# Other cuts of the weight loads in a fused feed-forward and attention kernel

## The edit

The feed-forward weights come in one transfer instead of two (96 KB and 256 KB), and `route`, `base` and `center` wait for it. The rotary weights of heads 0 to 7 come in one transfer instead of two of four heads; those of heads 8 to 15 stay one. The output weights come in two transfers of eight heads instead of one of 2 MB, and `wvo` waits for the half that it reads. The order of the loads, the queues and all computation stay.

```diff
--- before.py
+++ after.py
@@ -232,12 +232,13 @@
 
         x_loaded, gains_loaded = sem("x_loaded"), sem("gains_loaded")
         ident_loaded, tables_loaded = sem("ident_loaded"), sem("tables_loaded")
-        route_w_loaded, base_w_loaded, lora_loaded, qkv_w_loaded = sem("route_w_loaded"), sem("base_w_loaded"), sem("lora_loaded"), sem("qkv_w_loaded")
+        fw_loaded, lora_loaded, qkv_w_loaded = sem("fw_loaded"), sem("lora_loaded"), sem("qkv_w_loaded")
         wk_loaded = sem("wk_loaded")
 
         qb_nope_loaded = [sem(f"qb_nope_loaded{n}") for n in range(len(LOADS))]
-        rotary_loaded = [sem(f"rotary_loaded{n}") for n in range(len(LOADS))]
-        wv_loaded, wo_loaded, stored = sem("wv_loaded"), sem("wo_loaded"), sem("stored")
+        rotary_loaded = [sem(f"rotary_loaded{n}") for n in range(2)]
+        wv_loaded, stored = sem("wv_loaded"), sem("stored")
+        wo_loaded = [sem(f"wo_loaded{n}") for n in range(2)]
         pool_consts, pads_ready = sem("pool_consts"), sem("pads_ready")
         center_psum, centered = sem("center_psum"), sem("centered")
         gdiag_ready, gqs_psum, gqs_ready = sem("gdiag_ready"), sem("gqs_psum"), sem("gqs_ready")
@@ -293,19 +294,18 @@
 
             load(x_sb[:], x, x_loaded)
             load(consts[:, 0:C_MASK], consts_in[:, 0:C_MASK], ident_loaded)
-            load(fw[:, :, 0:RA], ffn_w[:, :, 0:RA], route_w_loaded)
-            load(fw[:, :, RA:FW], ffn_w[:, :, RA:FW], base_w_loaded)
+            load(fw[:], ffn_w, fw_loaded)
             load(qkv_wt[:], qkv_w, qkv_w_loaded)
             load(qb_nope[:, 0:4], qb_nope_in[:, 0:4], qb_nope_loaded[0])
             load(wk_raw[:], wk, wk_loaded)
-            load(rotary_raw[:, :, 0:4], rotary_in[:, :, 0:4], rotary_loaded[0])
-            load(rotary_raw[:, :, 4:8], rotary_in[:, :, 4:8], rotary_loaded[1])
+            load(rotary_raw[:, :, 0:8], rotary_in[:, :, 0:8], rotary_loaded[0])
             load(consts[:, C_MASK:C_ALL], consts_in[:, C_MASK:C_ALL], tables_loaded)
             load(qb_nope[:, 4:8], qb_nope_in[:, 4:8], qb_nope_loaded[1])
             load(qb_nope[:, 8:16], qb_nope_in[:, 8:16], qb_nope_loaded[2])
-            load(rotary_raw[:, :, 8:16], rotary_in[:, :, 8:16], rotary_loaded[2])
+            load(rotary_raw[:, :, 8:16], rotary_in[:, :, 8:16], rotary_loaded[1])
             load(wv_raw[:], wv, wv_loaded)
-            load(wo_t[:], wo_t_in, wo_loaded)
+            load(wo_t[:, 0:8], wo_t_in[:, 0:8], wo_loaded[0])
+            load(wo_t[:, 8:16], wo_t_in[:, 8:16], wo_loaded[1])
             for t in range(NT):
                 sp.wait_ge(out_ready, t + 1)
                 sp.dma_start(out[:, t, :], out_sb[:, t, :]).then_inc(stored, 16)
@@ -425,7 +425,7 @@
 
             def rotary_high(c):
                 heads = chunk_heads(c)
-                act.wait_ge(rotary_loaded[load_of(c)], 16)
+                act.wait_ge(rotary_loaded[c // 2], 16)
                 nc.scalar.copy(wq_hi[:, :, heads, KL:KD], rotary_raw[:, :, heads, :]).then_inc(rotary_hi, 1)
 
             def wvo_high(i):
@@ -776,8 +776,7 @@
                     pe.wait_ge(qkv_w_loaded, 16)
                     pe.wait_ge(gqs_ready, 1)
                 else:
-                    pe.wait_ge(base_w_loaded, 16)
-                    pe.wait_ge(route_w_loaded, 16)
+                    pe.wait_ge(fw_loaded, 16)
                     pe.wait_ge(centered, 1)
                 w = fw if i else qkv_wt
                 cols = w.shape[2]
@@ -870,7 +869,7 @@
             def wvo(i):
 
                 pe.wait_ge(wv_loaded, 16)
-                pe.wait_ge(wo_loaded, 16)
+                pe.wait_ge(wo_loaded[i // 2], 16)
                 if i < 2:
                     pe.wait_ge(keyT_ready, i + 1)
                 else:
```

## The program it belongs to

```python
def ffn(x):      # base weight, plus low-rank part gated by the 8 largest of 64 router values
    top_v, top_i = top_k(repeat(sigmoid(x @ router_W.T), 2) + biases, 8)
    gating = scattered(top_v, top_i) / top_v.sum(-1) * 8
    return x @ base_W.T + 2.0 * ((x @ A.T) * gating) @ B.T

def attn(x):
    q = rmsnorm(x @ w_qa.T, g_qa) @ w_qb.T             # 16 heads of 128 + 64 rotary
    kv = rmsnorm((x @ w_kva.T)[:, :64], g_kva) @ w_kvb.T   # keys 128, values 128 a head
    k_pe = rope((x @ w_kva.T)[:, 64:])                 # one rotary key for all heads
    p = softmax(causal(concat(q_nope, rope(q_pe)) @ concat(k_nope, k_pe).T * 192 ** -0.5))
    return (p @ v) @ w_o.T

x = x + 0.5 * ffn(layernorm(x))
x = x + attn(layernorm(x))
x = x + 0.5 * ffn(layernorm(x))
```

## Where the time went without the edit

| quantity | value |
|---|---|
| median time of 3 executions | 80.15 us (79.78 to 80.32) |
| profiled execution, span of the slowest core | 78.1 us (cores 76.1 to 78.1) |
| busy share TensorE / VectorE / ScalarE / GpSimd | 91% / 67% / 60% / 34% |
| granted TensorE clock, mean of the slowest core | 1.000 |
| large load queue: packets, MB | 3088, 7.31 |
| issues: feed-forward weights x2 / query-key-value weights / rotary x2 | from 1.63 / 2.93 / 4.54 us |
| issue of the output weights, and their landing after it | 12.38 us, 18.1 us |
| first and second rotary transfer, landing after issue | median 9.8 us |
| first matmul that reads the output weights | 33.56 us |
| ScalarE copy that scales chunk 0 | 20.45 us |

### Profiler output for the unedited kernel

One profiled execution on the slowest core, in us unless ns is written; L12 is line 12 of the kernel. 1 busy time (PEld: TensorE's weight loads), 2 busy tenths in 40 slices (PEclk: granted clock), 3 DMA queues, 4 the chain that ended last, 5 costly groups with the idle time before them and its releaser, 6 DMA issues.

```text
span 78.1 us, 1858 instructions; the slowest of 8 cores (76.1 to 78.1 us)
## 1 busy us (share of the span) xinstructions
PE 71.5 (91%) x610; PEld 59.1 (76%) x610; DVE 52.1 (67%) x228; ACT 47.0 (60%) x140; POOL 26.4 (34%) x52
## 2 busy tenths in 40 slices
PE   4999899999999899899999999999999999978930
PEld 4987665867778787659898779799988997948610
DVE  0091896658999066372858999999969669653830
ACT  6103411565657755885999999995988685512010
POOL 5045000599767977517330305300005200004000
PEclk9999999999999999999999999999999999999999
DMA  1779987999999820000000000000000000000011
GB/s 22 208 138 278 280 193 134 301 312 334 274 342 375 369 117 17 0 4 0 0 4 0 8 0 0 0 4 8 0 0 0 0 0 0 8 0 0 0 67 67
DMA packets 3321, 7.56 MB, mean 97 GB/s; under 512 B 560, under 2 KB 1904, under 8 KB 3184
## 3 DMA queue, kind: packets, MB, share of 16 engines
q1 hardware_dynamic: 3088, 7.31, 31.2%
q10 hardware_dynamic: 224, 0.13, 0.7%
HBM read 7.18 MB, written 0.26 MB: 95 GB/s over the span
## 4 chain that ended last, share of the span: by engine, by line
PE 72%; DMA 9%; DVE 5%; issue 4%; ACT 3%; SPq 3%; ACTq 0%
PE bank L766 15%; PE bank L930 11%; PE bank L900 9%; DMA qkv_wt<-in_qkv_w 9%; PE bank L961 7%; PE bank L866 6%; PE bank L881 5%; PE bank L976 4%; PE bank L805 3%; PE bank L785 3%; PE bank L815 3%; PE bank L838 3%; SPq L292 3%; PE bank L979 2%; ACT qb_nope L459 1%
## 5 line engine op out<-in xcount | busy, mean ns | idle before, releaser
L459 ACT ACTIVATE qb_nope<-qb_nope,low 128x128 f32<-128x128 f32 (+1 forms) x32 | 14.3, 449 | 0.3 <-DVE low L682 0.2
L682 DVE CUSTOM_DVE_ANT_0 qb_nope<-bank,consts 128x128 f32<-128x128 f32 (+1 forms) x32 | 9.8, 354 | 3.5 <-issue 3.5
L364 POOL TENSOR_TENSOR qnat<-qr 128x256 f32<-128x256 f32 x8 | 5.9, 733 | 9.3 <-DVE qr L671 9.3
L468 ACT COPY probT<-bank 128x512 f32<-128x512 f32 x12 | 7.1, 593 | 2.3 <-PE bank L766 2.1
L697 DVE TENSOR_TENSOR qb_nope<-qb_nope,inv 128x512 f32<-128x512 f32 x12 | 8.0, 684 | 0.1
L360 POOL TENSOR_TENSOR qr<-qnat,consts 128x256 f32<-128x256 f32 x8 | 6.4, 806 | 4.7 <-ACT qnat L442 4.7
L766 PE MATMUL bank<-consts,qb_nope 128*128 128x128 f32 x48 | 7.4, 277 | 0.2 <-DVE qb_nope L697 0.2
L442 ACT ACTIVATE qnat<-bank,rms 128x512 f32<-128x512 f32 x8 | 5.5, 686 | 3.0 <-PE bank L900 3.0
L331 POOL TENSOR_SCALAR b_var<-b_mv 128x1 f32<-128x1 f32 x2 | 0.8, 424 | 18.6 <-DVE b_mv L555 18.6
L900 PE MATMUL bank<-wq_hi,qlT 128*128 128x512 f32 x16 | 6.9, 433 | 0.0
L961 PE MATMUL bank<-probT,kc 128*64 128x128 f32 x96 | 6.3, 277 | 0.0
(11 more groups left out here) (150 smaller groups left out, 179.8 us busy)
## 6 DMA issues: line engine op xcount, KB each, us to landing
wo_t<-in_wo_t SPq DMA_DIRECT2D x1, 2048.0 KB, 18.1
qb_nope<-in_qb_nope SPq DMA_DIRECT2D x2, 384.0 KB, 9.5
qb_nope<-in_qb_nope SPq DMA_DIRECT2D x1, 768.0 KB, 11.8
wk_raw<-in_wk SPq DMA_DIRECT2D x1, 512.0 KB, 9.2
rotary_raw<-in_rotary SPq DMA_DIRECT2D x2, 256.0 KB, 9.8
rotary_raw<-in_rotary SPq DMA_DIRECT2D x1, 512.0 KB, 13.0
wv_raw<-in_wv SPq DMA_DIRECT2D x1, 512.0 KB, 13.8
qkv_wt<-in_qkv_w SPq DMA_DIRECT2D x1, 320.0 KB, 7.0
```

The costliest lines, as they stand in the source:

```text
L364: nc.gpsimd.tensor_tensor(qnat[:, n % QBUF, :, KL:KD], qr1[:, n % 2], qr2[:, n % 2], ALU.add).then_inc(rot_ready, 1)
L459: last = nc.scalar.activation(prob[:, n % BUF, part], neg[:, n % BUF, part], ACT.Exp, scale=-1.0, bias=low[:, t, h:h + 1], accum_out=den[: ...
L468: nc.scalar.copy(probT[:, n % BUF, :], probT_ps[:]).then_inc(probT_ready, 1)
L682: last = nc.vector.tensor_tensor_reduce(neg[:, n % BUF, part], score_ps[n % 2][:, part], mask[:, S - width:S], 1.0, BIG, ALU.add, ALU.min, ...
```

## Forecast, written ahead of the run

The prediction took TensorE, busy 91% of the span, as the bound: -0.44 us at the centring matmul plus 0 to 0.4 us at the router matmul, middle -0.2 us, gave 79.9 us, range 79.1 to 80.9.

## On the chip

Change in run time: +2.2%.

The changed kernel takes 82.05 us (81.51 to 82.60), against 79.97 us (79.54 to 80.32) for the kernel before in the same comparison: ratio 1.0223, 95% interval 1.0153 to 1.0293. It is slower: the interval lies wholly above 1.

A forecast was written before the change was run, and what follows sets the result against it.

The forecast's parts named there:

- TensorE sets the end: Whole span: TensorE is busy 91% of it, so the change matters only where TensorE still waits for weights.
- a late router matmul shifts what follows: From 7.06 us on: the stream is full up to the centring matmul, so the router matmul's start shifts everything.
- The first step that failed: Router matmul: feed-forward weights land at 7.0 to 7.6 us, so it starts 0 to 0.4 us later, absorbed afterwards.
- the 0.44 us wait for the query-key-value weights: Centring matmul: TensorE waits 0.44 us for weights landing about 9.9 us, which absorbs a later router start.
- The query-key-value weights were to land about 0.6 us earlier: Load queue: one issue of about 0.6 us ahead of these weights goes, so they land about 0.6 us earlier.
- the 0.44 us to be won: Centring matmul: with its weights landing earlier, it can start at most 0.44 us earlier.
- The second step that failed: Forecast sum: -0.44 us at the centring matmul plus 0 to 0.4 us at the router matmul, middle -0.2 us.
- The strongest way to slower: Router matmul: transfer lands 8.2 us, start 1.1 us late, 0.44 absorbed, 0.3 from rotary, about 81.1 us; slower chance 0.18.
- a delay of 0.3 to 0.7 us: First-chunk rotary weights, GpSimd low part: they land 0.3 to 0.7 us later, about nothing on the path.
- The output weights' split: Output weights: they land about 30.5 us and are first read at 33.6 us, so splitting them brings nothing.

## Looking back

### Why the prediction was wrong

The prediction was 79.9 us, range 79.1 to 80.9, most likely within 1% of the time before; the change takes 82.05 us, and its ratio to the kernel before is 1.0223. The main cause: with all feed-forward weights behind one completion, the router matmul, which needs 96 KB of the 352 KB, waits for the whole, and behind that wait of TensorE the granted clock falls to half on about two cores in three (15 of 24 core spans, from three executions on eight cores). In the profiled execution five cores then run for 3.4 us at half clock, which costs 1.4 us on each, and the kernel is as slow as its slowest core. With ten filler operations (20 matmuls in the trace) in the wait, and the loads as changed, the loss was 0.4% instead of 2.2%, although the router matmul started 0.7 us later still.

- That TensorE sets the end, and that a late router matmul shifts what follows, held.
- The first step that failed: the router matmul was to start 0 to 0.4 us later, which the 0.44 us wait for the query-key-value weights was to absorb. It started 1.1 us later in the mean (7.77 against 6.67 us). The estimate took longer rows and one issue less to bring the weights sooner, at 7.0 to 7.6 us; they landed at 6.9 to 8.1 us. With the old two transfers and the router matmul made to wait for both, it started at 7.74 us and the time rose by 2.2%: one transfer lands when the two do. The Trainium skill, "DMA: Bandwidth & Descriptors", section "Bandwidth", says to batch transfers for bandwidth; at this size, 352 KB, no gain from that was to be seen here.
- The query-key-value weights were to land about 0.6 us earlier, with one issue less ahead of them. They were issued 0.8 us earlier but landed 0.3 us later in the mean of the cores (9.3 against 9.0 us). And a wait for them of over 0.2 us, the 0.44 us to be won, had stood on two of the eight cores only.
- The second step that failed: the sum held no term for the clock. This is the larger part of the loss: the spans of the cores that kept it after the change average 77.62 us, like those of the kernel before (77.62 us in all), and the spans of those that lost it 79.39 us.
- The start was read on one core, the slowest, where the router matmul had waited 0.16 us. Other cores had waited up to 0.95 us already, since their transposes of x were done sooner (on core 1 at 6.03 us, on core 7 at 6.90 us). A start 1.1 us later adds to a wait of that size.
- The strongest way to slower that was named was that the one transfer lands as late as the later of the two, at 8.2 us, which with 0.3 us from the rotary weights gave 81.1 us. The landing came so, for six cores of eight within 0.6 us of 8.2 us. But its time was 1 us too low, as it too had no term for the clock.
- Rotary weights: a delay of 0.3 to 0.7 us with nothing on the path was expected. Nothing was on the path: with the feed-forward weights alone put back in two transfers the time was that of before (ratio 1.0013, 0.9972 to 1.0054). The delay did not come either: over the eight cores the first rotary transfer landed at 13.6 to 15.5 us, and the first of the smaller ones at 12.8 to 15.5 us before.
- The output weights' split brought nothing, as predicted: that same kernel still had it.
- The late start itself cost less than its size. Before, ScalarE had on four cores waited for the rotary weights, between the copies of the two transposed tiles, and TensorE for the second copy (0.37 to 0.87 us). The ScalarE timeline of core 0 in the kernel before, and then TensorE's:

```profile
13.57 0.37 ACT L400 COPY q_xT<-bank 128x256 f32<-128x256 f32 x1 [1.83 <-PE bank L766]
15.39 0.62 ACT L429 CAST wq_hi<-rotary_raw 128x512 fp32r<-128x512 f32 x1 [1.45 <-DMA rotary_raw<-in_rotary]
15.91 0.37 ACT L400 COPY q_xT<-bank 128x256 f32<-128x256 f32 x1
```

```profile
16.43 1.31 PE L838 MATMUL bank<-qkv_wt,q_xT 128*128 128x320 f32 x4 [0.83 <-ACT q_xT L400]
```

A start 1 us later finds these weights landed, or nearly: after the change ScalarE on core 0 still waits 0.38 us for them, but TensorE has no such wait. Core 0 starts its router matmul at 7.41 instead of 6.42 us and ends with a span of 77.3 us, against 78.1 us. Core 5, which had no such wait before and kept its clock too, starts 1.04 us later and ends 0.8 us later (76.9 against 76.1 us). That this wait explains all of what was absorbed was not tried; these are cores of one execution of each kernel.

### What to carry to other kernels

Cut a load by who waits for it first, not by the number of transfers: one completion makes the first user of a small piece wait for all of it. Where a change lengthens a wait of TensorE at the start of a busy stretch, look at the wait on every core, and at the granted clock behind the longest, since the price may be the work after the wait at half clock and not the wait. Filler matmuls in such a wait tell the two prices apart, and are themselves a cheap guard where the wait can't be had shorter (a loss of 0.4% here, where the fillers outlasted the wait on seven of eight cores).

### What the runs showed of the hardware

- The granted clock fell to 0.50 behind some waits of TensorE for the feed-forward weights (core 2 after the change: mean of 0.57 from 8 to 12 us). Over the profiled executions of the five kernels without fillers in the wait, 40 cores, all 15 waits of 1.56 us or more (up to 3.35 us) were followed by such a fall, and none of the 25 shorter ones (up to 1.55 us). That the limit lies just there is not shown by so few. The Trainium skill, "TensorE: Matmul & The Clock Gate", section "HAM oscillation", describes waits for data of about 3 to 5 us from which the engine comes back at the lower clock; here waits from 1.56 us on did it.
- The fall need not come at the end of the wait. On core 4 after the change the router matmul, at 8.09 us, still ran in 1.13 us; the granted clock was 1.00 from 8 to 9 us, 0.73 from 9 to 10 us and 0.50 from 10 to 12 us. The price was the same 1.4 us.
- Behind the two longest of these waits, 2.33 and 3.35 us, the half clock lasted 6.8 us, in the 13 other cases 3.4 us.
- One transfer of 352 KB and two of 96 and 256 KB completed at about the same time, though the large queue fell from 3088 to 2560 packets with the three new cuts: the router matmul that waited for everything started at 7.77 and 7.74 us.
